# Four layers on one core: where the first phase puts its feed-forward, the next layer's attention and its router lists

## The chip, the core and the metric

One core of a Trainium2 chip runs the whole program. The metric is the device time of an execution in microseconds (us); the time of a kernel is the median of its runs. The engines are TensorE (PE in the rows; its weight loads are PEld), VectorE (DVE), ScalarE (ACT), GpSimd (POOL) and SyncE (SP, which here only issues transfers). Each works through its own instructions in order and waits on semaphores for the others.

## The reference

Sixteen sequences of 128 tokens with 256 features pass through four layers. Each adds an attention and then a feed-forward to the residual stream, both on layer-normed rows. Cut to the two layers that matter here:

```python
x = x + _L0_xattn_ref(_layernorm(x), ctx, ctx, mask, ...)   # 16 heads of 16, over 128 keys, with alibi bias, then an output projection
x = x + _L0_ffn_ref(_layernorm(x), ...)                     # a shared SwiGLU, and routed experts on the first rows only
x = x + _L1_xattn_ref(_layernorm(x), ctx, ctx)              # each token attends among its own 16 heads: scores 16x16, causal
x = x + _L1_ffn_ref(_layernorm(x), ...)                     # 8 experts of 512, two chosen for each token by softmax of router logits
```

Layer 1's attention has no product that suits TensorE: for each token it multiplies 16 query heads with 16 key heads element by element, sums, takes a softmax over 16, and does the same with the values. Its feed-forward sends each token's row to two experts, so the kernel has to build, for each expert, a list of the tokens that chose it.

## The kernel before

**Phases.** Tokens are worked in four groups (`GROUPS`) of four tiles (`T`) of 128. The first phase takes one group in each of four turns. Then comes a routed stage (`last_rows`, L2838, and its partners on the other engines) with sixteen early expert tiles of layer 1 in TensorE's order, then the rest of layer 1's experts, layers 2 and 3 and layer 3's experts.

**One turn of the first phase** (`phase1`, L927 TensorE, L1478 ScalarE, L1871 VectorE, L2974 GpSimd) does layer 0 for group g and layer 1's attention for the group before, g-1. Its order on TensorE: turn the context rows (cT), keys (kT), values (v), turn the normed rows (xT0), queries (qT); eight attention units n of one tile's eight heads each (scores s, turned probabilities p, values v, and o, the turned result of a tile); turn the attention rows (aT), output projection (xo); turn layer 1's normed rows of group g-1 (xT3) and make its router logits (lg1); turn the second norm's rows (xT1); feed-forward: up, hT (turned hidden rows) and down in the order of `ffn_steps`, with the list's ranks (rk) amid the ups; layer 0's own router logits (lg).

**Layer 1's attention on VectorE** is a list of 43 pieces (`layer1_pieces`, L2073, and `layer1_rows_out`, L2155), called from `phase1` at places that constants fix. They are, in order: 1 the statistics of the query rows; 2 the query (waits until both context buffers of this layer are loaded); 3 to 10 the scores of two tiles, as multiply 0, multiply 1, reduce 0, multiply 2, reduce 1, multiply 3, reduce 2, reduce 3; 11 to 18 the same for the other two tiles; 19 mask, 20 largest, 21 shift; 22 total (waits for ScalarE's exponential), 23 inverse; 24 to 39 the values of the two pairs of tiles in the same eight steps each; 40 divide, 41 add to the stream, 42 statistics, 43 the normed rows into the tile norm_rows_layer, which raises `normed_l1`.

```python
L1_FRONT, L1_STEPS, L1_TAIL, L1_SHIFT = 10, (2, 2, 2, 2, 2, 1, 4, 2), (2, 2), 5
```

So ten pieces run before the first score maximum (`maxima`, L1876), 2 to 4 after each of the eight maxima, two ahead of each of the last two `norm_out` (L1884), and `until("end")` (L1902) runs the remaining twelve before the output projection is added to the stream. `L1_SHIFT` is the unit after which ScalarE takes the exponential of layer 1's scores.

**The router lists** of group g-1 (`lists`, L2327: thirteen pieces of `list_weights`, L2191, then nine of `list_places`, L2260) follow the second norm on VectorE (L1912 to L1914), at the head of the feed-forward. `list_weights` needs lg1, its eighth piece (`select`) releases the ranks on TensorE, its tenth (`probs`) needs ScalarE's exponential, and so does the first of `list_places`; the fifth of those needs rk. The last, `found`, raises `slots_found`.

**GpSimd** (L2974) takes the power -1/2 for each norm; in turns 2 and 3 it sends the rows of the lists made one turn earlier to the experts' rows in memory with eight indirect transfers (`scatter`, L2955), and then adds a bias to the group's stream (`x_bias`, L2935). After the last turn it scatters group 2 (L3097).

**SP** (`ctx_loads`, L609) loads the context for the next turn, and once `normed_l1` is raised the two context buffers of layer 1 for the next group and a fill of zeros. For the early tiles (`early_tiles`, L724) it waits for `early_planned`, loads the first expert's weights, waits until all rows of three groups are sent (`rows_sent`), and only then loads the rows of tiles 0 and 1. TensorE's first instruction after the turns (`early_turn(0)`, L1416) waits for these rows.

**The last turn** also plans the early tiles on VectorE (`plan_early_counts`, L2400; `plan_early_tiles`, L2412), amid the adds of the feed-forward; then VectorE begins `routed_start` (L1996).

**Loops.** Turn 0 is straight code; turns 1 to 3 are a loop on TensorE and ScalarE, turns 1 and 2 on VectorE, turns 2 and 3 on GpSimd. A plan of memory banks (`BankPlan`, L91) gives each product its bank and the count to wait for.

Of the kernel before, what the change touches and what calls it, by code (L numbers as in the profile page):

```python
# [28 lines left out]
P = 128  # L29
# [121 lines left out]
L1_FRONT, L1_STEPS, L1_TAIL, L1_SHIFT = 10, (2, 2, 2, 2, 2, 1, 4, 2), (2, 2), 5  # L151
# [9 lines left out]
STEPS = {"phase1": 116,  "moe3": 14, "last": 16}  # L161


def build(nc, ins, out):
# [32 lines left out]
    l1_keys = [("xT3", 0), ("xT3", 1), ("lg1",), ("rk",)]  # L197
    k1.remove(("lg",))
    at, mid = k1.index(("xT1", 0)), k1.index(("up", 2))
    k1f = k1[:at] + l1_keys[0:3] + k1[at:mid] + [("rk",)] + k1[mid:] + [("lg",)]  # L200
    k1.append(("lg",))
    j1 = bp.phase(k1, 1)
    jf = bp.phase(k1f, GROUPS - 1)
# [85 lines left out]
    moe[3] = moe_plan(3)  # L289

    ctx = ExitStack()
    with ctx:
# [292 lines left out]
        def _(sp):  # L585
# [23 lines left out]
            def ctx_loads():  # L609

                b, n = job(j1, ("cT", 1), 0)
# [8 lines left out]
                with sp.Fori(1, GROUPS - 1) as g:  # L620
                    b, n = job(jf, ("cT", 1), g)
                    sp.wait_ge(bank_full[b], n)
                    sp.dma_start(CG[:, :, :], ctx_in[ds((g + 1) * T, T), :, :].rearrange("t p n -> p t n")).then_inc(sem("ctx_loaded"), 16)
                    sp.wait_ge(sem("normed_l1"), g)
                    load_ctx2(ds(g * T, T))
                    zero_results(ds(g, 1))
                    sp.wait_ge(sem("rows_sent"), 16 * 2 * T * g)
                    sp.sem_inc(sem("norm_rows_free"), 1)
# [5 lines left out]
            def experts(layer):  # L634
# [89 lines left out]
                def early_tiles():  # L724
# [19 lines left out]
                    filled(jf, GROUPS - 2, ("xo", T - 1))  # L744
# [6 lines left out]
                    filled(jf, GROUPS - 2, ("acc", "y", T - 1))  # L751
# [103 lines left out]
        def _(pe):  # L855
# [71 lines left out]
            def phase1(plan, turn, g, prev):  # L927
# [5 lines left out]
                rows1(plan, turn, "v", W0["v"], cT)  # L933
                pe.wait_ge(sem("normed"), 2 * g + 1)
# [51 lines left out]
                if prev is not None:  # L986
                    layer1_logits(plan, turn, prev)
# [27 lines left out]
                logits(plan, turn, "lg", Wr0)  # L1015

# [396 lines left out]
            phase1(j1, 0, 0, None)  # L1413
            with pe.Fori(0, GROUPS - 1) as n:
                phase1(jf, n, n + 1, n)
# [46 lines left out]
        def _(act):  # L1462
# [15 lines left out]
            def phase1(plan, turn, g, prev):  # L1478
# [6 lines left out]
                for t in range(T):  # L1485
                    ps, b = full(plan, turn, ("v", t))
                    act.activation(V0[:, t, :, 0:HD], ps[:, 0:D].rearrange("p (h d) -> p h d", h=H), ACT.Copy).then_inc(bank_empty[b], 1)
                copy_cols(plan, turn, "xT0", xT)
                copy_cols(plan, turn, "qT", qT, CQ0)
                act.activation(EXPW[:, :], PAR[:, 0:1], ACT.Exp)  # L1490
                for n in range(UNITS + 4):
# [19 lines left out]
                if prev is not None:  # L1511
                    copy_cols(plan, turn, "xT3", kT)
                copy_cols(plan, turn, "xT1", xT)
                if prev is not None:
                    router_exps(prev)
# [11 lines left out]
                act.activation(LGA[:, ds(g * T * E, T * E)], ps[:, 0:T * E], ACT.Copy).then_inc(bank_empty[b], 1)  # L1527

# [204 lines left out]
            phase1(j1, 0, 0, None)  # L1733
            with act.Fori(0, GROUPS - 1) as n:
                phase1(jf, n, n + 1, n)
# [44 lines left out]
        def _(dve):  # L1780
# [90 lines left out]
            def phase1(plan, turn, g, prev, last_turn=False):  # L1871
# [20 lines left out]
                some(L1_FRONT)  # L1892
# [9 lines left out]
                until("end")  # L1902
# [7 lines left out]
                norm(lambda t: xg(g, t), lambda t: XN[:, t, :], 1e-5, 2 * g + 2, "normed")  # L1910

# [1271 lines left out]
```

## Time and profile before

| | us |
|---|---|
| median of 3 runs | 1546.43 |
| lowest, highest | 1545.72, 1557.77 |
| the profiled execution, its own time | 1551.53 |
| its span in the profile | 1549.8 |
| TensorE busy | 1296.7 (84%) |
| VectorE busy | 815.2 (53%) |
| ScalarE busy | 446.7 (29%) |
| GpSimd busy | 289.7 (19%) |

All times of rows are microseconds from the start of the profiled span. A row of the timeline has the start, the duration, the engine, the line of the kernel, the operation, output and inputs with their shapes, the number of instructions merged, and in square brackets how long the engine stood idle ahead of it and what ended that. A line can be that of a helper: all of VectorE's two-input operations are L1816, nearly all matrix products L867. The mean granted clock of TensorE is a share of 2.4 GHz.

### The profile page before, as it was taken

How to read it: one execution, taken by the hardware profiler on the slowest of the kernel's cores; microseconds unless marked ns; L12 is line 12 of the kernel's file. 1: busy time of each engine (PE TensorE's matmuls, PEld its weight loads, DVE VectorE, ACT ScalarE, POOL GpSimd, SP SyncE). 2: the span in 40 equal slices, each digit the busy share in tenths (PEclk: the TensorE clock that was granted, in tenths of full speed). 3: DMA queues.
4: the chain of work that ended last, by engine and by line, in shares of the span. 5: the costliest groups of instructions: out<-in, count | busy, mean ns of one | idle time of the engine just before them, and what ended most of it. 6: DMA issues, size and time to landing. Idle time of an engine off the chain costs nothing.

```text
span 1549.8 us, 25610 instructions
## 1 busy us (share of the span) xinstructions
PE 1296.7 (84%) x8186; PEld 1061.4 (68%) x8186; DVE 815.2 (53%) x2266; ACT 446.7 (29%) x1130; POOL 289.7 (19%) x307
## 2 busy tenths in 40 slices
PE   5887598587678897899977878787889999999996
PEld 3554364455466687888855656565789999999996
DVE  2339868879777774212245858586642222222221
ACT  2725236247122332111223233332311111111111
POOL 2010021030020020000224354442331111111111
PEclk9977778688689988999969989898899999999998
DMA  9996041060463487889401011110777888888884
GB/s 337 355 285 173 0 146 68 0 213 0 153 237 122 148 303 257 284 284 307 136 4 38 14 38 45 35 35 4 270 276 284 321 304 329 309 318 313 311 324 141
DMA packets 116318, 291.52 MB, mean 188 GB/s; under 512 B 8192, under 2 KB 90528, under 8 KB 101024
## 3 DMA queue, kind: packets, MB, share of 16 engines
q1 hardware_dynamic: 106032, 273.00, 50.3%
q0 software_dynamic: 10224, 17.77, 4.5%
q8 instruction: 30, 0.49, 0.1%
q14 instruction: 32, 0.26, 0.1%
HBM read 218.84 MB, written 71.90 MB: 188 GB/s over the span
## 4 chain that ended last, share of the span: by engine, by line
PE 50%; issue 18%; DVE 13%; DMA 7%; POOL 5%; ACT 4%; SPq 2%; DVEq 0%; POOLq 0%; ACTq 0%
PE bank L867 46%; DMA work<-in_moe 4%; POOL expert_rows_in L2961 2%; DVE work L2576 2%; DVE stats L1822 1%; ACT work L1501 1%; DVE extra L2071 1%; DVE extra L2065 1%; POOL rstd L2926 1%; PE bank L1173 1%; PE bank L966 1%; PE bank L1214 1%; ACT norm_cols L1641 1%; DVE row_max L1881 1%; DVE work L1816 1%
## 5 line engine op out<-in xcount | busy, mean ns | idle before, releaser
L867 PE MATMUL bank<-norm_cols,work 128*128 128x128 f32 x3424 | 423.7, 278 | 20.9 <-DMA work<-in_moe 14.8
L867 PEld LDWEIGHTS bank<-norm_cols,work 128*128 128x128 f32 x3424 | 412.7, 194 | 36.9 <-issue 26.5
L1816 DVE TENSOR_TENSOR extra<-bank,span 128x256 f32<-128x256 f32 x202 | 85.1, 423 | 379.5 <-ACT span L1600 379.5
L867 PE MATMUL bank<-work,extra 128*128 128x256 f32 x808 | 207.7, 381 | 0.0
L1600 ACT ACTIVATE span<-bank 128x256 f32<-128x256 f32 x202 | 77.6, 384 | 436.0 <-PE bank L867 436.0
L867 PEld LDWEIGHTS bank<-work,extra 128*128 128x128 f32 x808 | 138.9, 191 | 10.7
L3116 POOL DMA_INDIRECT out_x<-att_rows,slot_token x39 | 60.7, 1557 | 341.3 <-ACT att_rows L1610 287.6
L867 PE MATMUL bank<-norm_cols,weights 128*128 128x128 f32 (+2 forms) x480 | 104.8, 380 | 18.7 <-ACT norm_cols L1641 12.0
L2926 POOL TENSOR_TENSOR rstd<-var_eps,neg_half 128x4 f32<-128x4 f32 x18 | 18.3, 1019 | 471.1 <-DVE var_eps L1829 435.3
L867 PEld LDWEIGHTS bank<-norm_cols,weights 128*128 128x128 f32 x480 | 80.8, 228 | 36.9 <-ACT norm_cols L1641 16.5
L867 PE MATMUL bank<-work 128*128 128x256 f32 (+4 forms) x260 | 63.5, 383 | 38.3 <-ACT work L1641 14.8
L867 PE MATMUL bank<-weights,norm_cols 128*128 128x512 f32 (+1 forms) x192 | 85.2, 590 | 8.3 <-ACT norm_cols L1641 5.5
L1501 ACT ACTIVATE work<-bank,row_max 128x128 f32<-128x128 f32 x256 | 69.9, 397 | 41.4 <-DVE row_max L1881 41.4
L867 PEld LDWEIGHTS bank<-work 128*128 128x128 f32 (+1 forms) x260 | 39.9, 200 | 56.7 <-DVE work L1816 14.1
L867 PEld LDWEIGHTS bank<-weights,norm_cols 128*128 128x128 f32 x192 | 39.2, 217 | 39.8 <-issue 25.7
L2933 POOL TENSOR_TENSOR rstd<-var_eps,neg_half 128x2 f32<-128x2 f32 x48 | 35.2, 734 | 159.1 <-DVE var_eps L1829 158.8
L1881 DVE TENSOR_REDUCE row_max<-bank 128x4 f32<-128x512 f32 x64 | 41.1, 683 | 33.9 <-PE bank L867 33.8
L966 PE MATMUL bank<-ident,work 128*128 128x128 f32 x256 | 43.4, 323 | 17.7 <-ACT work L1507 17.7
L966 PEld LDWEIGHTS bank<-ident,work 128*128 128x128 f32 x256 | 33.1, 162 | 31.5 <-ACT work L1507 23.9
L867 PE MATMUL bank<-weights,ctx_cols 128*128 128x256 f32 x192 | 45.1, 386 | 0.0
L2961 POOL DMA_INDIRECT expert_rows_in<-norm_rows_layer,slot_index_group x32 | 36.3, 1134 | 46.3 <-DVE slot_index_group L2321 37.7
L1822 DVE BATCH_NORM_STATS2 stats<-x_stream 128x6 f32<-128x256 f32 (+1 forms) x112 | 40.6, 415 | 5.2 <-DVE x_stream L1816 2.7
(364 smaller groups left out, 1951.5 us busy)
## 6 DMA issues: line engine op xcount, KB each, us to landing
work<-in_moe SPq DMA_DIRECT2D x38, 2048.0 KB, 8.2
work<-in_moe SPq DMA_DIRECT2D x70, 1024.0 KB, 9.5
expert_rows_in<-zero SPq DMA_DIRECT2D x3, 5590.0 KB, 48.7
expert_rows_in<-zero SPq DMA_DIRECT2D x3, 5504.0 KB, 35.8
expert_rows_out<-zero SPq DMA_DIRECT2D x3, 5504.0 KB, 22.7
work<-in_moe SPq DMA_DIRECT2D x31, 512.0 KB, 5.7
weights<-in_moe SPq DMA_DIRECT2D x8, 1024.0 KB, 5.4
att_cols<-expert_rows_in SPq DMA_DIRECT2D x39, 130.0 KB
```

Source lines behind the costliest of these rows:

```text
L867: return pe.matmul(o, l, r, start=a, stop=z)
L966: last = pe.transpose(ps[:, h * P:(h + 1) * P], SC[:, w, 4 * x + h, :], ident[:, :])
L1501: last = act.activation(SC[:, u, h, :], ps[:, (h % 4) * P:(h % 4 + 1) * P], ACT.Exp, bias=MX[:, 32 + 8 * u + h:33 + 8 * u + h])
L1600: act.activation(SG[:, b, :], ps[:, 0:256], ACT.Silu).then_inc(sem("silu_slots"), 1)
L1816: return dve.tensor_tensor(o, a, b, op)
L1822: d(dve.bn_stats(ST[:, t, :], src(t)))
L1881: last = dve.tensor_reduce(MX[:, at:at + 4], ps[:, :].rearrange("p (h k) -> p h k", h=4), AX, ALU.max, negate=True)
L2576: return dve.scalar_tensor_tensor(o, a, scalar, b, op0, op1)
L2926: pool.tensor_tensor(RS[:, :], VE[:, :], neg_half[:, :], ALU.pow).then_inc(sem("rstd" + stream), 1)
L2933: pool.tensor_tensor(RS[:, part], VE[:, part], neg_half[:, part], ALU.pow).then_inc(sem(f"rstd_s{u}"), 1)
L2961: pool.indirect_dma_start(out=rows_to, out_offset=bass.IndirectOffsetOnAxis(ap=IDXG[:, 2 * t + k:2 * t + k + 1], axis=0), in_=rows[:, t, : ...
L3116: pool.indirect_dma_start(out=out_rows, out_offset=bass.IndirectOffsetOnAxis(ap=SLOTI[:, u:u + 1], axis=0), in_=YS[:, u, :], in_offset=Non ...
```

## The change

- Layer 1's attention is spread later over the turn. Eight pieces (not ten) run before the first maximum, then 2, 2, 2, 2, 2, 2, 1, 3 after the maxima, two and two before the last `norm_out`s, six more (`L1_MID`) ahead of the adds of the output projection. Then the output projection's adds and the second norm come at once, and the last nine pieces, 35 to 43, run in the feed-forward: one ahead of the first gate and one behind each gate, one between the first two adds, the last three ahead of the third add.
- The lists of group g-2 are made at the front of turn g, for g of 2 and 3, woven between pieces 2 and 9 on VectorE. On TensorE xT3 and lg1 stand between v and xT0, the ranks behind qT; on ScalarE the copies of xT3 behind those of v, the two exponentials behind the first exponential of the turn. Turn 1 makes no list. The lists of group 2 are made behind everything else of turn 3 ("back"), with the plan of the early tiles after them.
- ScalarE's exponential of layer 1's scores comes at unit 6, not 5.
- GpSimd takes the second norm's power ahead of that of layer 1's rows.
- SP's wait for the context load is for the turn's own cT; TensorE, ScalarE, VectorE, GpSimd and SP have all turns as straight code.

```diff
-L1_FRONT, L1_STEPS, L1_TAIL, L1_SHIFT = 10, (2, 2, 2, 2, 2, 1, 4, 2), (2, 2), 5
+L1_FRONT, L1_STEPS, L1_TAIL, L1_SHIFT = 8, (2, 2, 2, 2, 2, 2, 1, 3), (2, 2), 6
+L1_MID, L1_GATES = 6, (1, 1, 1, 1, 1)
...
+    at, mid = k1.index(("xT0", 0)), k1.index(("s", 0, 0))
+    k1f = k1[:at] + [("xT3", 0), ("xT3", 1), ("lg1",)] + k1[at:mid] + [("rk",)] + k1[mid:]
+    k1b = [("xT3e", 0), ("xT3e", 1), ("lg1e",), ("rke",)]
+    turns1 = [bp.phase(k1, 1), bp.phase(k1, 1), bp.phase(k1f, 1), bp.phase(k1f + k1b, 1)]
...
+    def listed(g):
+
+        return g - 2 if g >= 2 else None, g - 1 if g == GROUPS - 1 else None
...
-                with sp.Fori(1, GROUPS - 1) as g:
-                    b, n = job(jf, ("cT", 1), g)
-                    sp.wait_ge(bank_full[b], n)
+                for g in range(1, GROUPS - 1):
+                    b, n = job(turns1[g], ("cT", 1), 0)
+                    sp.wait_ge(bank_full[b], n + 1)
...
-            def phase1(plan, turn, g, prev):
+            def phase1(plan, turn, g, front=None, back=None):
                 pe.wait_ge(sem("ctx_loaded"), 16 * (g + 1))
...
                 rows1(plan, turn, "v", W0["v"], cT)
+                if front is not None:
+                    layer1_logits(plan, turn, front)
                 pe.wait_ge(sem("normed"), 2 * g + 1)
...
                 cols(plan, turn, "qT", W0["q"], xT)
+                if front is not None:
+                    list_ranks(plan, turn, front)
...
                 rows1(plan, turn, "xo", W0["o"], aT)
-                if prev is not None:
-                    layer1_logits(plan, turn, prev)
...
-                        if i == 2 and prev is not None:
-                            list_ranks(plan, turn, prev)
...
                 logits(plan, turn, "lg", Wr0)
+                if back is not None:
+                    layer1_logits(plan, turn, back, name="e")
+                    list_ranks(plan, turn, back, name="e")
...
-                some(L1_FRONT)
+                some(2)
+                if front is not None:
+                    weights = Pieces(list_weights(plan, turn, front, front, True)).some
+                    places = Pieces(list_places(plan, turn, front, front, True)).some
+                    logits_out(plan, turn)
+                    weights(8)
+                    some(1)
+                    weights(5)
+                    some(1)
+                    places(4)
+                    some(L1_FRONT - 4)
+                    places(7)
+                    settle()
+                else:
+                    some(L1_FRONT - 2)
...
-                until("end")
+                some(L1_MID)
                 dve.wait_ge(sem("x_biased"), g + 1)
...
-                if prev is not None:
-                    logits_out(plan, turn)
-                    lists(plan, turn, prev, prev, True)
...
+                some(L1_GATES[0])
+                for i in range(T):
+                    gate(i)
+                    some(L1_GATES[i + 1])
+                add_y(0)
+                some(1)
+                add_y(1)
+                until("end")
+                for t in range(2, T):
+                    add_y(t)
...
+                if back is not None:
+                    logits_out(plan, turn, name="e")
+                    lists(plan, turn, back, back, True, name="e")
+                    plan_early_counts()
+                    plan_early_tiles()
...
                 x_bias(g)
+                power(2 * g + 2)
                 if prev is not None:
                     power(2 * prev + 2, "_l1")
-                power(2 * g + 2)
```

## Rows read from the trace of the kernel before

**Rows 1.** Stretches (turns 1, 2, 3, routed stage): length, busy PE PEld DVE ACT POOL, clock, DMA

```profile
106.40:217.30 110.90, 80.08 (x468) 52.72 (x467) 90.03 (x162) 46.35 (x123) 6.36 (x5) 0.77 0.35 89
217.30:326.10 108.80, 80.60 (x461) 51.87 (x461) 88.33 (x162) 46.27 (x123) 16.68 (x13) 0.78 0.21 74
326.10:434.30 108.20, 80.42 (x472) 52.65 (x471) 91.82 (x181) 46.13 (x123) 23.78 (x21) 0.81 0.42 144
...
443.20:604.00 160.80, 141.88 (x868) 118.70 (x868) 112.75 (x271) 46.17 (x103) 11.94 (x12) 0.93 0.59 205
```

**Rows 2.** Timeline of VectorE, front of turn 2; then the query of turn 1

```profile
225.13 1.38 DVE L1837 TENSOR_SCALAR extra<-x_stream,mean_var,rstd 128x256 f32 x4 [1.12 <-POOL rstd L2926]
...
232.02 2.30 DVE L1816 TENSOR_TENSOR span<-extra,ctx_rows_layer 128x2048 f32<-128x2048 f32 x1
...
238.24 1.29 DVE L1881 TENSOR_REDUCE row_max<-bank 128x4 f32<-128x512 f32 x2
```

```profile
114.35 3.40 DVE L1837 TENSOR_SCALAR extra<-x_stream,mean_var,rstd 128x256 f32 x4 [1.12 <-POOL rstd L2926]
```

**Rows 3.** Timeline of VectorE, turn 2: end of attention, last nine pieces, second norm

```profile
283.20 0.42 DVE L1816 TENSOR_TENSOR att_rows<-bank,row_rec 128x256 f32<-128x256 f32 x1
...
285.99 1.76 DVE L1816 TENSOR_TENSOR products_dve<-extra,ctx_rows_by_dim 128x1536 f32<-128x1536 f32 x1
...
301.02 1.38 DVE L1837 TENSOR_SCALAR norm_rows_layer<-x_stream,mean_var,rstd 128x256 f32 x4 [1.16 <-POOL rstd L2926]
...
307.26 1.38 DVE L1837 TENSOR_SCALAR norm_rows<-x_stream,mean_var,rstd 128x256 f32 x4 [1.12 <-POOL rstd L2926]
```

**Rows 4.** Timeline of TensorE, turn 2: output projection, then layer 1's rows

```profile
286.16 6.06 PE L867 MATMUL bank<-weights,att_cols 128*128 128x256 f32 x16 [0.78 <-ACT att_cols L1474]
302.45 1.97 PE L874 MATMUL bank<-ident,norm_rows_layer 128*128 128x128 f32 x8 [10.23 <-DVE norm_rows_layer L1837]
```

**Rows 5.** Timeline of VectorE: lists and last add of turn 2; first gate of turn 0

```profile
308.91 0.19 DVE L2189 COPY small<-bank 128x32 f32<-128x32 f32 x1 [0.27 <-PE bank L867]
...
317.18 0.19 DVE L1816 TENSOR_TENSOR small<-bank,list_len 128x32 f32<-128x32 f32 x1 [2.66 <-PE bank L867]
...
318.38 0.16 DVE L2321 CAST slot_index_group<-small 128x8 uint32<-128x8 f32 x1
...
325.48 0.42 DVE L1816 TENSOR_TENSOR x_stream<-x_stream,bank 128x256 f32 x1 [0.44 <-PE bank L867]
```

```profile
96.57 0.42 DVE L1816 TENSOR_TENSOR work<-bank,work 128x256 f32<-128x256 f32 x1 [7.13 <-ACT work L1521]
```

**Rows 6.** Last turn's lists: VectorE, GpSimd's first scatter, SP's row load, TensorE

```profile
407.13 1.38 DVE L1837 TENSOR_SCALAR norm_rows_layer<-x_stream,mean_var,rstd 128x256 f32<-128x256 f32 x4 [1.23 <-POOL rstd L2926]
...
424.26 0.16 DVE L2321 CAST slot_index_group<-small 128x8 uint32<-128x8 f32 x1
```

```profile
425.25 1.04 POOL L2961 DMA_INDIRECT expert_rows_in<-norm_rows_layer,slot_index_group  x1 [11.91 <-DVE slot_index_group L2321]
```

```profile
441.17 1.88 SPq L658 DMA_DIRECT2D att_cols<-expert_rows_in  x2
```

```profile
443.23 0.69 PE L1062 MATMUL bank<-ident,att_cols 128*128 128x128 f32 x2 [8.84 <-DMA att_cols<-expert_rows_in]
```

**Rows 7.** Timeline of TensorE, front of turn 1, and layer 0's router logits of turn 1

```profile
107.26 1.07 PE L874 MATMUL bank<-ident,ctx_rows 128*128 128x128 f32 x8
...
116.25 1.04 PE L874 MATMUL bank<-ident,norm_rows 128*128 128x128 f32 x8
...
216.11 1.85 PE L867 MATMUL bank<-w_router,norm_cols 128*128 128x8 f32 x16
```

**Rows 8.** Timeline of ScalarE, front of turn 1: load of the exponential's table, first use

```profile
122.53 1.28 ACT L1490 ACT_TABLE_LOAD   x1
123.83 0.20 ACT L1490 ACTIVATE exp_ready<-head_parity 128x1 f32<-128x1 f32 x1
```

**Rows 9.** Transfers by issue: queue, count, size, median us to landing

```profile
ctx_rows_by_dim<-in_ctx_by_dim SPq DMA_DIRECT2D x4, 512.0 KB, 7.4
```

More of the change, by code:

```diff
@@ L1412, in _ @@
             pe.wait_ge(sem("score_bias_ready"), 1)
-            phase1(j1, 0, 0, None)
-            with pe.Fori(0, GROUPS - 1) as n:
-                phase1(jf, n, n + 1, n)
+            for g in range(GROUPS):
+                phase1(turns1[g], 0, g, *listed(g))
             early_turn(0)
@@ L1476, in copy_cols, with phase1 @@
                         act.activation(dst[:, m, :], ps[:, :], ACT.Identity, bias=col_bias[:, bias, m:m + 1]).then_inc(bank_empty[b], 1)
-            def phase1(plan, turn, g, prev):
+            def phase1(plan, turn, g, front=None, back=None):
+                prev = g - 1 if g else None
                 copy_cols(plan, turn, "cT", cT)
@@ L1490, in phase1 @@
                 act.activation(EXPW[:, :], PAR[:, 0:1], ACT.Exp)
+                if front is not None:
+                    router_exps(front)
                 for n in range(UNITS + 4):
@@ L1527, in phase1 @@
                 act.activation(LGA[:, ds(g * T * E, T * E)], ps[:, 0:T * E], ACT.Copy).then_inc(bank_empty[b], 1)
+                if back is not None:
+                    copy_cols(plan, turn, "xT3e", kT)
+                    router_exps(back)
             def router0_exp():
@@ L1732, in _ @@
             act.wait_ge(sem("const_loaded"), 16 * len(consts))
-            phase1(j1, 0, 0, None)
-            with act.Fori(0, GROUPS - 1) as n:
-                phase1(jf, n, n + 1, n)
+            for g in range(GROUPS):
+                phase1(turns1[g], 0, g, *listed(g))
             router0_exp()
@@ L1869, in _, with phase1 @@
             sm = lambda i, n=E: small[:, i, 0:T * n].rearrange("p (t e) -> p t e", t=T)
-            def phase1(plan, turn, g, prev, last_turn=False):
+            def phase1(plan, turn, g, front=None, back=None):
+                prev = g - 1 if g else None
                 norm(lambda t: xg(g, t), lambda t: XN[:, t, :], 1e-5, 2 * g + 1, "normed")
@@ L1910, in phase1, with gate @@
                 norm(lambda t: xg(g, t), lambda t: XN[:, t, :], 1e-5, 2 * g + 2, "normed")
-                if prev is not None:
-                    logits_out(plan, turn)
-                    lists(plan, turn, prev, prev, True)
                 dve.wait_ge(sem("x_loaded"), 16 * (GROUPS - 1))
-                def add_y(t):
-                    ps, b = full(plan, turn, ("acc", "y", t))
-                    tt(xg(g, t), xg(g, t), ps[:, 0:D], ALU.add).then_inc(bank_empty[b], 1)
-                for i in range(T):
+                def gate(i):
                     ps, b = full(plan, turn, ("up", i))
@@ L2830, in straight @@
                 step[0], step[2] = step[0] + step[2], 0
[L2832 to L2837 removed]
+            for g in range(GROUPS):
+                straight(lambda: phase1(turns1[g], 0, g, *listed(g)))
             def last_rows():
@@ L2972, in gather, with phase1 @@
                                                 in_offset=bass.IndirectOffsetOnAxis(ap=IDXP[:, u, 2 * t + k:2 * t + k + 1], axis=0)).then_inc(sem(f"rows_gathered{u}"), 16)
-            def phase1(plan, turn, g, prev, sent=None):
+            def phase1(g, sent=None):
+                prev = g - 1 if g else None
                 power(2 * g + 1)
```

53 lines of the change are left out of this document (18 added, 35 removed).

## The prediction

> **What bounds the kernel now.** I read the stretches first. Turns 1 to 3 last 110.9, 108.8 and 108.2 us; VectorE is busy 90.0, 88.3 and 91.8 of them, TensorE about 80, at a mean clock of 0.77 to 0.81 of 2.4 GHz [rows 1]. So VectorE is the longer engine, with some 58 idle us in the three turns. In the routed stage behind them TensorE is busy 141.9 of 160.8 us at 0.93: it is the bound there, and its first instruction decides when the stage begins [rows 1].
>
> Then VectorE's timeline of turn 2. It starts at 217.3. The front ends with the first maximum at 238.24 (20.9 us in) [rows 2]. The attention ends at 283.62 (45.4 us later) [rows 3]. The last pieces of layer 1 run until 302.40; meanwhile TensorE, done with the output projection at 292.22, stands idle 10.23 us [rows 3, 4]. Adds and second norm end at 308.64; I call this point T0. The feed-forward takes 17.3 us more, to 325.90 [rows 3, 5]. VectorE makes the lists at its head, and they cost almost nothing there: turn 0, which has none, shows VectorE idle for 7.13 us after its T0 until the first gate [rows 5].
>
> Last, the end of turn 3, the chain that opens the next stage: layer 1's rows of group 2 are ready at 408.51, the lists at 424.42 (16 us later), and from there scatter, landing and row load take 18.8 us, until TensorE begins the early tiles at 443.23 after 8.84 idle us [rows 6]. In this chain the lists run inside the feed-forward, so only these 8.84 us are exposed.
>
> **The change, part by part.** The sum is VectorE's path through the turns; I write the starts of the new turns as S1 (106.4, unchanged), S2, S3.
>
> *Front of turn 1, no lists.* Two pieces fewer run ahead of the first maximum. The last three of the front (multiply 3, reduce 2, reduce 3) take 232.02 to 238.24, 6.2 us; the two that go are 4.0 of it [rows 2]. In turn 1 the query ends at 117.75 [rows 2]; six pieces (226.51 to 234.2 in turn 2, 7.7 us) end at 125.5, so 19.1 us after S1. TensorE's first scores follow the end of ScalarE's 124.03 [rows 8] closely, so VectorE hardly waits.
>
> *Attention.* Twenty pieces instead of twenty-one: two are added (4.0 us), three leave (6.2 us). 45.4 - 2.2 is 43.2 if the waits stay as they are. They grow if the exponential of layer 1, one unit later, holds up piece 22, or if VectorE, with only two pieces before the third `norm_out`, waits there for TensorE. I take 44.5, ends 41 and 46.
>
> *Middle.* The six pieces cost 6.2 us (multiply 3, reduce 2, reduce 3) and 2.4 us (three pieces from 283.5 to 285.99 [rows 3]): 8.6 us. They lie beside the output projection, which ends 292.22 - 283.62 = 8.6 us after the attention [rows 3, 4]. Adds and norm as now: 302.4 to 308.64, 6.3 us. Together 14.9 us, where the kernel before needs 25.0; here the moved pieces are gained.
>
> *Feed-forward.* The nine moved pieces, 285.99 to 302.40, are 16.4 us [rows 3]. The first fills 1.8 us of the wait for the first gate, 7.1 us [rows 5]. Then come four gates and four adds at 0.42 [rows 5], some 0.4 after overlap, 3.2 us; the other eight pieces, 14.6; waits and settling 0.7. T0 + 25.6 against 17.3. Piece 43 ends at T0 + 24.3. TensorE's third and fourth down products share banks with the first two adds and so end late; its own router logits, 1.85 us [rows 7], end near T0 + 21, which is 4.6 us before the next turn's start.
>
> Turn 1: 19.1 + 44.5 + 14.9 + 25.6 = 104.1 against 110.9. S2 = 210.5.
>
> *Lists at the front of turns 2 and 3.* The query ends 9.2 us after the start (226.51 - 217.3) [rows 2]. TensorE's cT, kT and v take 9.0 us (107.26 to 116.25) [rows 7], so v ends at 4.4; layer 1's transposes, copies and logits need another 3.7 to 6.5 (1.85 for 16 logits [rows 7], 6.5 from 302.45 to 308.91 [rows 4, 5]). VectorE then waits 0 to 1.7 us. From xT0 to ScalarE's first exponential is 7.8 us (116.25 to 124.03) [rows 7, 8], so the router's exponential runs 16 to 19 us into the turn, while VectorE has ranks, selection and one piece done by 13 or 14.5: 3 to 4 us of waiting. The rest of the lists (7.0 us in all: 308.91 to 318.54 less the wait of 2.66 [rows 5]) and five pieces bring the first maximum to 27 to 30; I take 28, that is 11 us over a front without lists.
>
> The table load lies on that path: it takes 1.28 us, and the exponential starts at 123.83, 0.02 us after it [rows 8]. The Trainium skill (ScalarE: Activation LUTs, What ACT_TABLE_LOAD costs) gives about 2.66 us for a switch of sets, with a drain behind the load; by that each front would be 1.4 us later and the sum 2.8 us higher, 1573 us. The trace disagrees with the drain, and its 1.28 us stands.
>
> Turn 2: 28 + 44.5 + 14.9 + 25.6 = 113.0 against 108.8. S3 = 323.5. Turn 3 until layer 1's rows: 28 + 44.5 + 14.9 + 24.3 = 111.7, at 435.2.
>
> *Back.* TensorE has nothing else left. Rows to logits 4.5 (high clock) to 6.5 us [rows 4, 5], lists 7.0 us: 11.5 to 13.5, I take 12.5, at 447.7. Then 18.8 us as before [rows 6]: TensorE begins the early tiles at 466.5, not 443.23, **23.3 us later**. GpSimd's scatter waits for nothing else, and plan and start of the routed stage lie under it on VectorE.
>
> *Costed at nothing.* SP loads layer 1's context when the rows are ready, now 1.3 us before the next turn; 7.4 us to landing [rows 9] plus an issue end near 6.6, the query asks at 9.2. If that cover goes, the excess is paid in each turn. The bias on GpSimd stands behind the scatter, which now waits for the front's lists: it ends some 42 us into the turn, its reader comes at 80. Beside it the query took 3.40 us and not 1.38 [rows 2], so up to 2 us a turn either way. Straight code in place of loops: 0 to 0.3 us a turn gained, taken at 0. The earlier context load frees TensorE's front of a wait that is off the path. In the routed stage VectorE is not late at the first gate now, so little comes back: 0 to -3.
>
> **Sum.** -6.8 in turn 1, +4.2 in turn 2, and +25.9 between S3 and the first early tile: the last lists are now made when the feed-forward no longer hides them. 23.3 us on the profiled execution's 1551.5 is 1574.8; on the median of the runs, 5.1 us lower, 1569.7. I say 1570. Own range: fronts 27 to 30, attention 41 to 46, back 30.3 to 32.3 give +10 to +33 if all go one way; 1561 to 1577 is likely.
>
> **Rivals.**
>
> *TensorE keeps its high clock in the turns (not slower).* Place: the waits on it. In the turns the granted clock is 0.77 to 0.81, so part of them runs at 1.2 and not 2.4 GHz [rows 1]. At 2.4 the transposes ahead of the feed-forward would halve (1.97 to about 1.05 [rows 4, 7]) and the first up product likewise: first gate about 2.7 us earlier, three times; attention 41 instead of 44.5, three times; fronts 26.5; back 1 us: -22.6 together, so 1547. It decides from about half of that. For it: TensorE's longest gap in the turn shrinks. Against: it still stands idle some 6 us while VectorE adds and norms. The Trainium skill (TensorE: Matmul & The Clock Gate, Part 1) says that an idle array falls to half clock; by that the gap of 6 us would keep the feed-forward's head slow, and the trace agrees for the gap of 10.23 us, whose first eight transposes took 1.97 us and not 1.05.
>
> *The lists hide at the front.* If VectorE would wait there anyway, the first maximum stays at 21 and two turns give back 14: 1556. For: lists hide in the feed-forward now. Against: VectorE, not TensorE, is late at the first maximum in turn 2 (no idle time in its row [rows 2]).
>
> *More waiting than I sum up.* Front 30, attention 46, full back chain: +32, 1579.
>
> *It doesn't do what it says:* the gates are held by the pieces between them and TensorE's feed-forward ends later, which is in the 25.6; nothing else in the code speaks for that.
>
> **Numbers.** Forecast 0.66, high clock 0.13, lists hidden 0.11, more waiting 0.10. A measurement of this kernel can tell about 1% from no change, 15.5 us. Faster by more needs the first two rivals together and more: 0.05. Slower by more: nearly all of the forecast, all of the third and a third of the second, 0.77. Within: 0.18. Range 1552 to 1581, which leaves out most of the high-clock case.
>
> **What would show it.** Right: turn 1 near 104 us and turn 2 near 113 on VectorE; the first maximum some 28 us into turns 2 and 3, with waits on lg1 and on the router's exponential in front; layer 1's rows of group 2 near 435; `slots_found` some 12 us later; TensorE idle over 25 us before its first early tile near 466. Wrong: turns 2 and 3 under 105 us, or an early tile before 455.

## The result, and the profile of the changed kernel

The changed kernel takes 1575.47 us (median of 4 runs, 1573.28 to 1580.61), the one before 1546.08 beside it: a ratio of 1.017, 95% interval 1.0139 to 1.0202. It is slower: by 29 us by these medians, by 26 by the ratio, where 23.3 were forecast. The profiled execution took 1575.18 us, its span is 1573.4; against the profiled execution of before that is 23.6 us.

First the stretches of turns 1 and 2, of turn 3 until layer 1's rows, from there to the first early tile, and the routed stage, as in [rows 1]:

```profile
106.45:206.48 100.03, 75.84 (x442) 48.49 (x445) 83.08 (x134) 45.49 (x122) 6.36 (x5) 0.83 0.44 105
206.48:319.00 112.52, 80.42 (x458) 52.14 (x460) 87.35 (x163) 44.91 (x122) 15.82 (x13) 0.77 0.22 74
319.00:437.50 118.50, 84.69 (x454) 53.11 (x455) 87.32 (x161) 45.38 (x123) 14.77 (x13) 0.74 0.19 66
437.50:470.36 32.86, 6.06 (x38) 5.51 (x39) 23.83 (x74) 3.22 (x6) 7.88 (x8) 0.50 0.85 287
470.36:604.00 133.64, 118.60 (x730) 98.58 (x731) 89.62 (x196) 37.81 (x84) 6.97 (x7) 0.94 0.59 202
```

Turn 1, which has no lists now, is 10.9 us shorter (100.0 against 110.9). Turn 2 is 3.7 longer. From turn 3's start to the first early tile it takes 151.4 us where it took 117.1 (326.1 to 443.23), 34.2 more. The sum is +27.1: the first early tile at 470.36 and not 443.23. Behind it 3.5 us come back (1103.0 us to the end of the span, 1106.6 before). In the fourth stretch TensorE is busy 6 of 32.9 us at half of its clock: this is the place where nothing hides the last lists.

The end of turn 3 answers to [rows 6]: layer 1's rows, the wait for the logits and the lists on VectorE, the first scatter on GpSimd, SP's row load, the first early tile on TensorE.

```profile
436.09 1.38 DVE L1847 TENSOR_SCALAR norm_rows_layer<-x_stream,mean_var,rstd 128x256 f32<-128x256 f32 x4 [1.20 <-POOL rstd L2950]
...
443.97 0.19 DVE L2217 COPY small<-bank 128x32 f32<-128x32 f32 x1 [5.83 <-PE bank L872]
...
450.43 0.16 DVE L2349 CAST slot_index_group<-small 128x8 uint32<-128x8 f32 x1
```

```profile
451.41 1.04 POOL L2985 DMA_INDIRECT expert_rows_in<-norm_rows_layer,slot_index_group  x1 [15.43 <-DVE slot_index_group L2349]
```

```profile
468.23 1.46 SPq L663 DMA_DIRECT2D att_cols<-expert_rows_in  x2
```

```profile
470.36 0.69 PE L1070 MATMUL bank<-ident,att_cols 128*128 128x128 f32 x2 [22.90 <-DMA att_cols<-expert_rows_in]
```

Rows at 437.47, lists 13.1 us later, the tile 19.8 us behind them; TensorE stands idle 22.9 us ahead of it, 8.84 before [rows 6].

The fronts of turns 2 and 3 on VectorE (copy of the router's logits, first use of the exponential, first maximum; [rows 2] shows the front without lists):

```profile
218.14 0.19 DVE L2217 COPY small<-bank 128x32 f32<-128x32 f32 x1 [2.47 <-PE bank L872]
...
227.33 0.19 DVE L2268 TENSOR_REDUCE row_max<-small 128x4 f32<-128x32 f32 x1 [5.52 <-ACT small L1587]
...
237.63 1.29 DVE L1892 TENSOR_REDUCE row_max<-bank 128x4 f32<-128x512 f32 x2
...
333.55 0.19 DVE L2217 COPY small<-bank 128x32 f32<-128x32 f32 x1 [5.37 <-PE bank L872]
...
342.88 0.18 DVE L2268 TENSOR_REDUCE row_max<-small 128x4 f32<-128x32 f32 x1 [5.66 <-ACT small L1587]
...
355.56 1.29 DVE L1892 TENSOR_REDUCE row_max<-bank 128x4 f32<-128x512 f32 x2 [2.41 <-PE bank L872]
```

The first maximum comes 31.2 and 36.6 us into the turn, not 28. In brackets stand three waits: the logits (2.5 and 5.4 us), the exponential (5.5 and 5.7), and in turn 3 the first scores (2.4). ScalarE's timeline of turn 2 shows what the exponential stood behind:

```profile
224.98 0.69 ACT L1483 ACTIVATE q_cols<-bank,col_bias 128x512 f32<-128x512 f32 x1 [1.03 <-PE bank L872]
225.68 1.28 ACT L1500 ACT_TABLE_LOAD   x1
...
227.09 0.21 ACT L1587 ACTIVATE small<-small 128x32 f32<-128x32 f32 x1
```

Its input was ready when VectorE had written the shifted logits, at 218.8. And TensorE: layer 0's router logits at the end of turn 1, then turn 2's values (the last product ahead of layer 1's rows) and its first score; behind them the same three for turn 3, whose start is 319.00:

```profile
201.71 2.17 PE L872 MATMUL bank<-w_router,norm_cols 128*128 128x8 f32 x16
...
210.80 3.62 PE L872 MATMUL bank<-weights,ctx_cols 128*128 128x256 f32 x16
...
226.02 0.38 PE L872 MATMUL bank<-work,ident_bf 128*128 128x512 bf16 x1 [0.75 <-ACT q_cols L1483]
...
314.23 3.42 PE L872 MATMUL bank<-w_router,norm_cols 128*128 128x8 f32 x16
...
326.21 3.62 PE L872 MATMUL bank<-weights,ctx_cols 128*128 128x256 f32 x16
...
352.78 0.64 PE L872 MATMUL bank<-work,ident_bf 128*128 128x512 bf16 x1 [11.96 <-DVE list_len L1826]
```

In turn 3 the first score waits 11.96 us for VectorE's last reading of the rank product. The plan of the banks of PSUM (the memory that TensorE writes its products into) says why: the rank product lies in bank 4 in turn 2 and in bank 1 in turn 3, and scores use banks 0 to 3.

### The profile page after: what moved, and what is told of

Its sections match the earlier page's. It is cut to its first block, busy times and chain, and to the rows that moved or that the text cites. A ratio compares the mean times of both kernels' runs of the same rounds, so it can differ in the third digit from the quotient of the medians.

```text
span 1573.4 us, 25015 instructions
## 1 busy us (share of the span) xinstructions
PE 1299.5 (83%) x8174; PEld 1063.0 (68%) x8186; DVE 814.7 (52%) x2266; ACT 444.6 (28%) x1130; POOL 286.5 (18%) x307
## 4 chain that ended last, share of the span: by engine, by line
PE 54%; DVE 22%; issue 6%; DMA 5%; ACT 5%; POOL 4%; SPq 2%; DVEq 0%; POOLq 0%; ACTq 0%
PE bank L872 50%; DMA work<-in_moe 3%; DVE extra L2093 2%; DVE extra L2099 2%; DVE work L2604 2%; DVE span L1826 2%; ACT work L1513 2%; DVE row_max L1892 2%; DVE stats L1832 2%; PE bank L879 1%; POOL expert_rows_in L2985 1%; DVE products_dve L1826 1%; PE bank L975 1%; DVE work L1826 1%; DVE norm_rows L1847 1%
## 5 line engine op out<-in xcount | busy, mean ns | idle before, releaser
L872 PE MATMUL bank<-norm_cols,work 128*128 128x128 f32 x3424 | 421.2, 277 | 17.3 <-DMA work<-in_moe 10.5
L872 PEld LDWEIGHTS bank<-norm_cols,work 128*128 128x128 f32 x3424 | 410.8, 193 | 32.6 <-issue 19.8
L872 PE MATMUL bank<-norm_cols,weights 128*128 128x128 f32 (+2 forms) x480 | 112.8, 401 | 18.4 <-ACT norm_cols L1652 11.3
L872 PEld LDWEIGHTS bank<-norm_cols,weights 128*128 128x128 f32 x480 | 85.7, 240 | 38.8 <-ACT norm_cols L1652 16.0
L975 PEld LDWEIGHTS bank<-ident,work 128*128 128x128 f32 x256 | 32.8, 162 | 29.4 <-ACT work L1519 15.3
L872 PE MATMUL bank<-weights,work 128*128 128x256 f32 (+1 forms) x176 | 46.3, 407 | 6.6 <-DVE x_stream L1826 6.5
L872 PE MATMUL bank<-work,ident_bf 128*128 128x512 bf16 x52 | 20.8, 470 | 34.8 <-ACT work L1513 18.2
```

What stands on the lines that cost most here:

```text
L872: return pe.matmul(o, l, r, start=a, stop=z)
L975: last = pe.transpose(ps[:, h * P:(h + 1) * P], SC[:, w, 4 * x + h, :], ident[:, :])
```

## The experiments

All kernels were timed against the kernel before, and each ratio is to its runs beside them. Turn 0 is the same code in most of them, but the start of turn 1 lies between 99.4 and 107.5 us in the profiled executions, so places are counted from there. "Lists" are the last ones, of group 2; "tile" is the first early tile.

| kernel | us | ratio to before (95%) | turn 1 | turn 2 | turn 3 to lists | turn 1's start to tile |
|---|---|---|---|---|---|---|
| before | 1546.08 | | 110.9 | 108.8 | 98.3 | 336.8 |
| changed | 1575.47 | 1.017 (1.0139 to 1.0202) | 100.0 | 112.5 | 131.6 | 363.9 |
| e1 old end | 1566.12 | 1.0114 (1.0078 to 1.0149) | 100.1 | 115.8 | 122.3 | 356.7 |
| e2 weave | 1568.75 | 1.0124 (1.0091 to 1.0157) | 100.1 | 112.9 | 125.0 | 357.6 |
| e3 exponential first | 1561.42 | 1.0083 (1.0050 to 1.0116) | 100.0 | 109.2 | 121.8 | 350.3 |
| e4 gates | 1558.15 | 1.0068 (1.0043 to 1.0093) | 97.3 | 108.9 | 125.5 | 351.5 |
| e5 = e3 + e4 | 1548.65 | 1.0008 (0.9987 to 1.0029) | 97.2 | 102.6 | 117.6 | 336.9 |
| e6 = e5 + bank | 1547.30 | 0.9994 (0.9978 to 1.0011) | 100.2 | 102.0 | 118.3 | 340.0 |
| e7 = e5 + old end, three pieces earlier | 1537.57 | 0.9935 (0.9910 to 0.9960) | 97.2 | 102.6 | 107.9 | 326.0 |
| e8 = e7 + bank | 1535.78 | 0.9910 (0.9880 to 0.9939) | 97.2 | 102.6 | 104.6 | 322.8 |
| e9 changed + 24 | 1579.27 | 1.0186 (1.0156 to 1.0217) | 100.0 | 112.4 | 132.4 | 364.5 |
| e10 = e8 + 24 | 1537.78 | 0.9941 (0.9923 to 0.9960) | 97.1 | 102.6 | 105.9 | 324.0 |
| e11 changed + 50 | 1564.41 | 1.0099 (1.0077 to 1.0121) | 100.4 | 109.6 | 124.8 | 353.3 |
| e12 = e8 + 50 | 1541.72 | 0.9952 (0.9935 to 0.9969) | 97.5 | 102.2 | 110.7 | 329.0 |

My theory was that VectorE's path through the turns, with the last lists exposed at its end, makes the loss. The first four runs undo or repair one part each.

**e1: the last turn ends as before.**

```diff
-                some(L1_MID)
+                if back is None:
+                    some(L1_MID)
+                else:
+                    until("end")
...
+                if back is not None:
+                    logits_out(plan, turn, name="e")
+                    lists(plan, turn, back, back, True, name="e")
                 dve.wait_ge(sem("x_loaded"), 16 * (GROUPS - 1))
```

(and the partners on TensorE, ScalarE and GpSimd in the order of the kernel before)

> The new order in turns 0 to 2, the old end in turn 3: there all 43 pieces are done ahead of the adds and the lists of group 2 stand at the feed-forward's head, as in the kernel before. Theory (the last lists cost because nothing hides them): turn 3's attention ends near 398 as in the changed kernel, its layer-1 rows come 18.8 us later near 417, the lists 16 us behind them near 433, the first early tile 18.8 us behind those near 452, where the changed kernel has it at 470.4 and the one before at 443.2. Time 1557, that is 18 us under the changed kernel and 11 over the one before. Rival (the loss sits in the two fronts with lists and the last lists cost little): turn 3 loses at the adds what it gains at its end, and the time stays within 4 us of 1575.

Measured 1566, 9 us under the changed kernel and not 18; the intervals of the two ratios just overlap, but the tile comes 7.2 us earlier as well. VectorE's rows and lists, and the tile:

```profile
423.05 1.38 DVE L1851 TENSOR_SCALAR norm_rows_layer<-x_stream,mean_var,rstd 128x256 f32<-128x256 f32 x4 [1.23 <-POOL rstd L2959]
...
440.68 0.16 DVE L2358 CAST slot_index_group<-small 128x8 uint32<-128x8 f32 x1
```

```profile
459.37 0.69 PE L1073 MATMUL bank<-ident,att_cols 128*128 128x128 f32 x2 [8.64 <-DMA att_cols<-expert_rows_in]
```

From the rows (424.43) to the lists 16.4 us, to the tile 18.5 more, TensorE's idle time again 8.6: these hold. The rows themselves came 25.0 us behind the attention and not 18.8. I had carried over the 18.8 of the kernel before, which has 12 pieces left there; the new spread leaves 15. The other 5 us of the miss at the tile are a front (turn 2, 34.1) and an attention (turn 3, 44.3) that were longer in this execution, in code that is the changed kernel's up to there. So the end costs, but e1 undoes it in part only.

**e2: two more pieces ahead of the logits, three in the wait for the exponential.** (`some` runs the next pieces of layer 1's attention, `weights` and `places` those of the lists.)

```diff
+                    some(2)
                     logits_out(plan, turn)
                     weights(8)
-                    some(1)
+                    some(L1_FRONT - 5)
                     weights(5)
                     some(1)
-                    places(4)
-                    some(L1_FRONT - 4)
-                    places(7)
+                    places(11)
```

> Only the order of VectorE's front in turns 2 and 3: two more pieces of layer 1 ahead of the router's logits, three (0.68, 1.76 and 1.21 us) between the selection and the router's exponential; the same eight pieces in all. Theory (VectorE sets the front and its waits of 2.5 to 5.4 us for the logits and 5.5 us for the exponential are empty time): the first maximum of turn 2 comes 27 us after the start and not 31.2, that of turn 3 32 and not 36.6; the time falls by 8 to 10 us, to 1566. Rival (the first scores wait for TensorE or a bank whatever VectorE does): first maxima within 1.5 us of 31.2 and 36.6, time 1573 to 1577. Second rival: the front gets shorter, but the attention behind it gives it back (over 45 us instead of 41.9 and 42.8).

The fronts are 29.4 and 28.6 us (the wait for the exponential 2.85 and 2.66), but the attentions behind them take 44.3 and 44.7 instead of 41.9 and 42.8. The theory holds for the fronts; whether the attention is longer because the front is shorter, as the second rival has it, stays open: e6's turn 1, where nothing differs from e5, has an attention of 44.3 us at a clock of 0.77, and e5's takes 41.7 at 0.84. Under the changed kernel by some 7 us, by intervals that overlap.

**e3: ScalarE's exponentials ahead of the query copies.**

```diff
-                copy_cols(plan, turn, "qT", qT, CQ0)
+                if front is None:
+                    copy_cols(plan, turn, "qT", qT, CQ0)
                 act.activation(EXPW[:, :], PAR[:, 0:1], ACT.Exp)
                 if front is not None:
                     router_exps(front)
+                    copy_cols(plan, turn, "qT", qT, CQ0)
```

> Only ScalarE's order in turns 2 and 3: the table load and the router's two exponentials ahead of the two query copies instead of behind them. Theory (the 5.5 us in which VectorE waits for the exponential is ScalarE standing behind the query product, not the exponential itself): the exponential of turn 2 runs near 221 and not at 227.1, VectorE's wait in front of the probabilities falls from 5.5 us to under 1, first maxima 5 us earlier in both turns, time 1564 to 1566. Rival (the wait moves on): ScalarE now holds the query copies while it waits for VectorE, TensorE's first scores come later, first maxima within 1.5 us of now, time 1573 to 1577. A table switch back for the copies would show as a second table load of 1.28 us in each of these fronts.

ScalarE in turn 2 (which starts at 205.19 here):

```profile
218.33 1.28 ACT L1501 ACT_TABLE_LOAD   x1
219.62 0.20 ACT L1501 ACTIVATE exp_ready<-head_parity 128x1 f32<-128x1 f32 x1
219.73 0.21 ACT L1589 ACTIVATE small<-small 128x32 f32<-128x32 f32 x1
221.78 0.21 ACT L1594 ACTIVATE small<-small 128x4 f32<-128x4 f32 x1 [1.84 <-DVE small L1828]
221.96 0.69 ACT L1483 ACTIVATE q_cols<-bank,col_bias 128x512 f32<-128x512 f32 x1
```

The exponential runs 14.5 us into the turn, where the changed kernel has it at 20.6; VectorE doesn't wait for it in either turn, no second load appears, and the fronts are 25.5 and 27.9. 13 to 14 us come off by both counts (ratio and place of the tile). The wait was ScalarE's order.

**e4: three pieces ahead of the first gate.**

```diff
-L1_MID, L1_GATES = 6, (1, 1, 1, 1, 1)
+L1_MID, L1_GATES = 6, (3, 1, 1, 0, 0)
```

> Three of the nine moved pieces ahead of the first gate instead of one, in turns 1 to 3; the other pieces as they are. Theory (VectorE sets the end of the feed-forward and the 5.44 us it waits for the first gate are empty): the layer-1 rows come 3.6 us earlier behind the second norm (20.4 us, not 24.0) in all three turns; turn 3's 3.6 us reach the first early tile whole, those of turns 1 and 2 in part, because the next front waits longer for the router's logits: time 1565 to 1570. Rival (TensorE's down products and the adds set the end, not the pieces): rows at 24 us behind the second norm, time 1573 to 1577. Or the first gate is held by the pieces and comes later than 7.1 us behind the second norm, and the feed-forward with it: slower than 1577.

VectorE, first gate and layer 1's rows of turn 1; then the pair of TensorE rows that differs, the third and fourth down products, in e4 and behind it in the changed kernel:

```profile
184.99 0.42 DVE L1826 TENSOR_TENSOR work<-bank,work 128x256 f32<-128x256 f32 x1 [1.98 <-ACT work L1529]
...
197.70 1.39 DVE L1847 TENSOR_SCALAR norm_rows_layer<-x_stream,mean_var,rstd 128x256 f32<-128x256 f32 x4 [1.20 <-POOL rstd L2950]
```

```profile
192.30 1.97 PE L872 MATMUL bank<-weights,work 128*128 128x256 f32 x8
```

```profile
198.38 3.54 PE L872 MATMUL bank<-weights,work 128*128 128x256 f32 x8 [2.07 <-DVE x_stream L1826]
```

The gate comes as late as ever (8.49 us behind the start of the second norm's last step in both), the rows 21.2 us behind the norm and not 24.0: 2.8 us, not 3.6, because VectorE now waits for the last gate. The time falls by more than forecast all the same, to 1558. I had expected a longer wait for the next turn's logits; it went to nothing, while the wait for the exponential grew to 6.3 us. The first adds come earlier, and with them TensorE's last two down products, which no longer wait 2.07 us for a bank, and the whole front behind them. They also run faster: 1.97 us and not 3.54, and the next turn's keys behind them 3.67 and not 5.37. The clock of turn 1's feed-forward is 0.84, in the changed kernel 0.78. So part of e4's gain is TensorE's clock, and not VectorE's filled wait alone.

**e5 and e6: both repairs together, then the bank.**

```diff
-    turns1 = [bp.phase(k1, 1), bp.phase(k1, 1), bp.phase(k1f, 1), bp.phase(k1f + k1b, 1)]
+    turns1 = [bp.phase(k1, 1), bp.phase(k1, 1), bp.phase(k1f, 1, 1), bp.phase(k1f + k1b, 1, 1)]
```

> The router's exponentials ahead of the query copies (as in e3) and three pieces ahead of the first gate (as in e4) together. Theory (two empty waits of VectorE on one path, so the gains add): from the start of turn 1 to the first early tile e3 took 13.6 us and e4 12.4 us off the changed kernel's 363.9; together 26 to 28, because in e4 the logits are no longer waited for and in e3 the exponential isn't: 337, where the kernel before has 336.8. Time 1547 to 1550, level with the kernel before. Rival (both win the same wait twice, because with one of them gone TensorE or ScalarE sets the front): 348 to 351, time near 1558.

> e5, and turn 3's plan of PSUM banks begins where turn 2's does, so that the rank product lies in bank 4 and not in bank 1, which the first scores need. Theory (the 2.41 us that VectorE waits at turn 3's first maximum, and the 12 us that TensorE stands idle ahead of it, are this bank and nothing else; turn 2, whose rank product has bank 4, shows neither): both go, turn 3's front is 2.4 us shorter than in e5 and as long as turn 2's within 0.5 us; time 2 to 3 us under e5. Rival (the first scores of turn 3 are late because TensorE runs at the lower clock there): the wait stays over 1.5 us, time within 1 us of e5.

e5 gives 336.9 us to the tile and 1548.65: the gains add, and the change is level with the kernel before. Its fronts are 23.1 and 25.5 us. In e6 turn 3's front is 23.15, the wait of 2.41 is gone, and TensorE's first score has 0.75 us ahead of it; that the bank made this wait is shown. But e6's attention of turn 3 took 46.0 us instead of 42.8, with new or longer waits for TensorE (of 2.14, 2.19 and 3.89 us), and the times of e5 and e6 can't be told apart. e6's longer way to the tile (340.0) comes from its turn 1, which has e5's code and took 100.2 us instead of 97.2.

**e7 and e8: the old end on top.**

```diff
-                    some(L1_TAIL[t - 2])
+                    some((L1_TAIL if back is None else (3, 4))[t - 2])
```

> e5 with the old end in turn 3 (as in e1) and three pieces more ahead of the end of its attention, so that twelve are left behind it as in the kernel before and not fifteen. Theory (the last lists cost because the feed-forward no longer hides them): e1 brought the lists from 94.9 to 85.5 us behind turn 3's first maximum; three pieces less behind the attention take about 4 us more off; e4's 2.85 us in turn 3 is not there any more. First early tile 9 to 12 us earlier than in e5, time 1537 to 1540, under both the changed kernel and the one before. Rival (turn 3 only trades a late adding of x for late lists): first early tile within 3 us of e5's, time 1545 to 1550.

> e7 with e6's plan of banks in turn 3. Theory: 2 to 3 us under e7, near 1535, some 0.7% under the kernel before. Rival (the routed stage does not use an earlier start, because the weights of its first tiles are not there): the first early tile comes near 325 us behind the start of turn 1, but the time stays above 1543.

e7 brings the tile 10.9 us forward (326.0), the time to 1537.57; e8 another 3.2 (322.8) and 1535.78, 0.9% under the kernel before. e7 takes two steps at once: the old end, and three more pieces ahead of the end of turn 3's attention (47.4 us, in e5 42.8), so that twelve are left behind it and not fifteen. With the fronts repaired, these two together are worth 11 us by the trace and by the ratio (1.0008 to 0.9935), and turn a tie into a gain; their shares were not measured apart. e7 and e8 can't be told apart in time.

**e9 to e12: is it TensorE's clock?** 24 or 50 transposes of the identity in the gap ahead of the feed-forward, overwritten by the real ones:

```diff
+                ps, b = fill(plan, turn, ("xT1", 0))
+                for n in range(24):
+                    pe.transpose(ps[:, 0:P], ident[:, :], ident[:, :])
                 pe.wait_ge(sem("normed"), 2 * g + 2)
                 turn_rows(plan, turn, "xT1", XN)
```

> The changed kernel, and in each turn 24 transposes of the identity on TensorE between the output projection and the transposes of the second norm's rows, into a bank that is overwritten behind them: TensorE has work in most of the 6 us in which it stood idle. Rival 1 of the prediction, taken by itself (TensorE would be faster with no gap in the turn): the eight transposes behind the gap take near 1.05 us and not 1.97, the first up product half as long, the first gate comes some 2.7 us earlier (under 6 us behind the second norm, not 7.1), time 5 to 8 us under the changed kernel's 1575. Against it (the clock does not follow this gap, or the fill work runs past the end of the norm): transposes at 1.97 us, gates at 7.1 us or later, time 1574 to 1583.

> The same 24 transposes a turn in e8. If the clock follows the gap: first gates of turns 0 to 2 come 2 to 2.7 us earlier, but in turns 1 and 2 three pieces already lie in that wait and leave 1.98 us of it, in turn 3 the lists leave none; so 2 to 5 us under e8, 1531 to 1534. If it does not: the time of e8 or up to 6 us more.

> As e9 with 50 transposes a turn instead of 24: at the 0.116 us each that e9 shows they take 5.8 us and leave nothing of the gap of 6.0 us, where 24 left 3.4 us of it and the eight transposes behind it at 1.94 and 1.70 us. Rival 1 of the prediction once more: with no gap the eight transposes take near 1.05 us, the first gate comes 2 to 2.7 us earlier, time 1568 to 1571. Against it: transposes still over 1.7 us, or the fill work falls to the lower clock itself and runs past the norm; time 1575 to 1585.

> The same 50 transposes a turn in e8. If the clock stays up without the gap: first gates of turns 1 and 2 come 2 us earlier, the wait of 1.98 us in front of them goes, time 2 to 4 us under e8's, 1532 to 1534. If not: 1536 to 1542, no gain over e8 within its interval.

TensorE in turn 1: the changed kernel, then with 24 (e9), then with 50 (e11).

```profile
181.80 1.97 PE L879 MATMUL bank<-ident,norm_rows 128*128 128x128 f32 x8 [6.03 <-DVE norm_rows L1847]
```

```profile
176.24 2.78 PE L997 MATMUL bank<-ident 128*128 128x128 f32 x24
182.45 1.94 PE L879 MATMUL bank<-ident,norm_rows 128*128 128x128 f32 x8 [3.42 <-DVE norm_rows L1850]
```

```profile
174.95 5.62 PE L997 MATMUL bank<-ident 128*128 128x128 f32 x50
181.19 1.10 PE L879 MATMUL bank<-ident,norm_rows 128*128 128x128 f32 x8 [0.62 <-DVE norm_rows L1850]
```

With 24 the transposes behind the gap stay at 1.94 us (1.70 in turn 2) and nothing is gained. With 50 they take 1.10, the first gate comes 2.63 us earlier in each of turns 1 to 3 (5.86 behind the start of the norm's last step, not 8.49), and e11 is 0.7% under the changed kernel. In turn 1 the gain is offset: its attention and its feed-forward, the changed kernel and then e11,

```profile
125.41:167.12 41.71, 30.77 (x272) 19.26 (x270) 36.62 (x52) 28.00 (x85) 0.00 (x0) 0.84 0.55 128
...
181.74:206.48 24.74, 21.09 (x74) 13.14 (x75) 17.30 (x30) 6.86 (x18) 1.01 (x1) 0.78 0.00 1
```

```profile
122.20:166.50 44.30, 35.73 (x278) 22.53 (x277) 36.61 (x51) 28.18 (x85) 0.00 (x0) 0.77 0.58 139
...
181.13:202.95 21.82, 17.79 (x77) 11.22 (x78) 17.30 (x29) 6.86 (x19) 1.01 (x1) 1.00 0.00 0
```

show the feed-forward 2.9 us shorter at the full clock (1.00, 0.78 before), and the attention 2.6 longer at 0.77 instead of 0.84. The turn as a whole takes 100.4 us, 100.0 before; e11's gain lies in turns 2 and 3.

e10 and e12 gain nothing over e8. In e12 turn 3 puts the lists into the feed-forward, and there the fill hurts. TensorE, then VectorE:

```profile
394.70 8.08 PE L1001 MATMUL bank<-ident 128*128 128x128 f32 x50
402.62 1.04 PE L881 MATMUL bank<-ident,norm_rows 128*128 128x128 f32 x8
```

```profile
404.49 0.19 DVE L2282 TENSOR_REDUCE row_max<-small 128x4 f32<-128x32 f32 x1 [6.54 <-ACT small L1596]
```

The 50 transposes begin as the norm ends and take 8.08 us; ScalarE's copies, and the router's exponential queued behind them, are late by that, and the lists with them (21.2 us behind the rows, in e8 16.0). A fill in turns 1 and 2 alone was not run, but e12's own turns speak against it: their feed-forwards are 2.9 and 2.7 us shorter than e8's, what stands ahead of them is 3.3 and 2.3 longer, and the two turns together take 199.7 us, in e8 199.8.

## Why the prediction was right in kind, and which terms were mis-sized

| term | forecast | measured (turns 1, 2, 3) |
|---|---|---|
| front without lists | 19.1 | 19.0 |
| front with lists | 28 (27 to 30) | 31.2, 36.6 |
| attention | 44.5 (41 to 46) | 41.7, 41.9, 42.8 |
| middle | 14.9 | 14.6, 14.6, 14.6 |
| second norm to next turn | 25.6 | 24.7, 24.9 |
| second norm to layer 1's rows | 24.3 | 24.0, 24.2, 24.4 |
| rows to lists | 12.5 | 13.1 |
| lists to tile | 18.8 | 19.8 |
| turn 1 | 104.1 | 100.0 |
| TensorE idle ahead of the first early tile | over 25 | 22.9 |
| first early tile against before | +23.3 | +27.1 |

*Right.* The mechanism: turn 1 gains, turns 2 and 3 pay for lists at the front, and the end of turn 3 is exposed. The middle, the feed-forward and the chain behind the lists came within 1 us a turn. e5 to e7 put the end, with the three pieces, at 11 us; e3 and e4 bear on the rest. That the sum came so near is in part luck: two misses of opposite sign, 11.8 us in the fronts and 7.1 in the attention, leave 3.8 at the tile with the small ones, and the 3.5 us that came back behind it bring the profiled execution to +23.6, beside the 23.3 of the sum.

*Mis-sized: the fronts, 11.8 us too low together.* The step "VectorE then waits 0 to 1.7 us" for the logits failed: it took TensorE's layer 0 router logits at 1.85 us, ending near T0 + 21. They ended at T0 + 22.1 in turn 1, VectorE's turn ended 0.9 us earlier than forecast, and the next turn's three products (cT, kT, v) took 10.5 us and not 9.0; so the values ended 7.9 us into turn 2 and not 4.4. In turn 3, with the logits at 3.42 us and the three products at 12.2, they ended at 10.8. The step "3 to 4 us" for the exponential was 5.5, since the exponential came 20.6 us into the turn and not 16 to 19. And the bank of turn 3 is a wait that the sum lacks, though the plan in the code showed it; e6 removes it.

*Mis-sized the other way: the attention, 7.1 us too high.* The working gave 43.2 "if the waits stay as they are", and I added 1.3 for waits that were to grow. In turn 2 the wait at the third `norm_out`, which I had named, did grow, from 1.82 to 2.53 us, and 1.48 at the second last maximum became 1.77 at the last. But the 2.34 us at the first `norm_out`, which the working does not mention, went to nothing: 43.2 less 1.3 is the 41.9 measured. And I took turn 2's 45.4 us for all turns, where turn 3 had 41.8 before; there the attention grew, to 42.8.

*Costed at nothing.* No front waits for layer 1's context. The bias on GpSimd lies beside turn 3's attention, where one product takes 3.01 us and not 1.76. In the routed stage 3.5 us came back, where up to 3 were allowed. The 0 to 0.3 us a turn for straight code rest on no row, and no run tests them.

*The rivals.* The clock: in the change itself it does not come true, turns 2 and 3 run at 0.77 and 0.74. With TensorE's gap filled under half of it does (e11: tile 10.6 us earlier, where the rival's sum was 22.6), and e4 gets some of it without a fill. The Trainium skill (TensorE: Matmul & The Clock Gate, Part 1) says that an idle array falls to half clock; the gap of 6.03 us with 1.97 us behind it agrees, and so do the 1.10 us behind a gap of 0.62 in e11. The lists hiding at the front: not as written (31.2 and 36.6), but e5's 23.1, only 4.2 us over a front without lists, shows that most of them can, with the two waits repaired. More waiting than summed: true of the fronts, outweighed by the attention.

*The table load.* In e3 the first activation stands 0.01 us behind the 1.28 us load, as in [rows 8]. The Trainium skill (ScalarE: Activation LUTs, What ACT_TABLE_LOAD costs) adds a drain to the load; no run here shows it.

## What to carry to other kernels

Moving a small chain of work (lists: 7 us of VectorE) can cost more in waits for the other engines than in instructions (here 8.0 us of VectorE's waits in turn 2 and 13.4 in turn 3, beside 7 us of work): look, on each engine of the chain, at what stands in the queue ahead of its step, as ScalarE's exponential stood behind two copies here. A wait for a first result is a place for pieces that are due anyway, and what they free further on can be worth more than the wait. And the last turn of a pipeline deserves its own order, since what a later turn would hide has no cover there.

## What the hardware showed that I had not expected

The same instructions at the same place ran at either clock from turn to turn of one execution: layer 0's router logits 2.17 and 3.42 us, and the wait for layer 1's logits behind them was 2.5 in one turn and 5.4 in the next (in e1 5.3 and 5.5, in e3 2.5 both times). And in turn 1 filling the gap raised the clock of the filled stage without shortening the turn: in e11 turn 0's feed-forward has its fill too (first gate 5.89 us behind the start of the norm's last step), and turn 1's attention behind it ran at 0.77 where the changed kernel has 0.84. So of the 2.9 us that turn 1's own feed-forward gained, its attention had lost 2.6. The fill is not shown to be the cause: in e6, with no fill at all, turn 1's attention ran at 0.77 too and took the same 44.3 us. Why the clock is lower there stays open.
